# Another order of GpSimd's indirect DMAs among its scalings of attention probabilities

## What was changed

Only the text of GpSimd's list changes. No instruction is added or removed on any engine.

```diff
         POOL_ORDER = """
-            sl30:-1 st11:-2 gb4:-7 gd3:-4 gb7:-7 st2:-1 st1:-1 st8:-1 gd4:-4 st7:-2 st10 wl:-2 gd2:-4 gd6:-4 lv3:+1
-            gd5:-5 gb6:-7 lv4:+1 sl10:-1 rw5:+1 gb9:-6 gb8:-7 st6:-1 gb5:-6 gd7:-5 lv5:+1 gb10:-6 sl00:-1 sl01:-1
-            sl11:-1 gd9:-4 st5:+1 st0 rs:-2 gb3:-7 st9:-1 gb11:-6 st4:-1 gd1:-3 gb2:-6 gd0:-4 gd10:-4 gd8:-5 gb1:-6
-            rw4:+2 sl31 st3:-1 sl20 sl21 gb0:-6"""
+            sl30:-1 st2:-1 st11:-2 gd3:-4 gd5:-5 gb1:-7 wl:-2 lv3:+1 lv4:+1 sl10:-1 st1:-1 st7:-2 gd4:-4 gb9:-6 gb0:-7 rw5:+1 lv5:+1
+            sl00:-1 st8:-1 gd2:-4 gd7:-5 gb8:-6 gb4:-7 sl01:-1 st6:-1 gd6:-4 gb5:-6 gb7:-7 sl11:-1 st10 rs:-2 st9:-1 gd1:-3 gd9:-4 gd8:-5
+            gb10:-6 gb6:-7 rw4:+2 sl31 st5 st4:-1 gd0:-4 gb3:-6 sl20 st0 st3:-1 gd10:-4 gb11:-6 sl21 gb2:-6"""
```

## What the kernel has to compute

```python
def _L0_attn_ref(x, query_mat, key_mat, value_mat, linear_m1):
    ...
    w = jnp.einsum('bhtd,bhzd->bhtz', q, k) * d_k ** 0.5
    ...
    w = jnp.where(causal, w, -jnp.inf)
    w = jax.nn.softmax(w, axis=-1)
    o = jnp.einsum('bhtz,bhzd->bhtd', w, v)
    o = o.transpose(0, 2, 1, 3).reshape(o.shape[0], o.shape[2], -1)
    return jnp.einsum('btc,cz->btz', o, linear_m1)

def _L0_ffn_ref(x, ws1, bs1, ws2, bs2, We1, Be1, We2, Be2, Wr, br):
    ...
    shared = _gelu(x @ ws1 + bs1) @ ws2 + bs2
    aff = jax.nn.softmax(x @ Wr + br, axis=-1)
    vals, idx = jax.lax.top_k(aff, K)
    ...
    def step(acc, p):
        W1, B1, W2, B2, g = p
        h = _gelu(x @ W1 + B1)
        return (acc + g[..., None] * (h @ W2 + B2), None)
    routed, _ = jax.lax.scan(step, jnp.zeros_like(x), (We1, Be1, We2, Be2, gates_e))
    return shared + routed + x

xn = _layernorm(x, axis=-1)
x = x + _L0_attn_ref(xn, ...) + _L0_ffn_ref(xn, ...)
```

## The kernel as it stood

| what | value |
|---|---|
| time, median of 3 runs | 206.25 us (205.29 to 226.4) |
| the profiled execution: its span on the slowest core | 205.8 us |
| spans of the eight cores in it | 199.2 to 205.8 us |
| PE (TensorE matmul) busy | 189.6 us, 92% |
| DVE (VectorE), ACT (ScalarE) busy | 138.5 us, 67%; 134.5 us, 65% |
| POOL (GpSimd) busy | 104.0 us, 51% |
| the chain that ended last | PE 82%, DVE 11%, DMA 3%, ACT 2%, POOL 0% |
| scalings (L506), 64 | 50.2 us, mean 797 ns |
| scatters of rows (L521), 12 | 12.2 us, mean 1019 ns |
| gathers of expert weights (L530), 11 | 10.9 us, mean 992 ns |
| gathers of results (L537), 12 | 11.8 us, mean 982 ns |
| loads of tokens, each from issue to landing | median 2.8 us |

### Profiler output for the unedited kernel

The page is one execution under the profiler, slowest core; times in us unless marked ns, Lnnn a source line. Parts: engine busy times, 40 slices in busy tenths (PEclk is TensorE's granted clock), DMA queues, the critical chain, the costliest instruction groups (busy, mean ns, idle before and its releaser), DMA issues.

```text
span 205.8 us, 3960 instructions; the slowest of 8 cores (199.2 to 205.8 us)
## 1 busy us (share of the span) xinstructions
PE 189.6 (92%) x1449; PEld 146.1 (71%) x1449; DVE 138.5 (67%) x354; ACT 134.5 (65%) x298; POOL 104.0 (51%) x131
## 2 busy tenths in 40 slices
PE   7499887699999999999999699999999999999891
PEld 2378665468768788787897478978787777777560
DVE  0746779968777762777656756568746788679642
ACT  2358564939957863878686657788767774885210
POOL 7354700598899470130077747235150689895400
PEclk9969999969999999999999889999999999999999
DMA  4700999901103233611343133221003110110001
GB/s 125 251 38 1 292 277 327 297 29 41 38 16 101 77 107 98 209 76 54 102 128 107 51 110 97 77 102 29 26 0 130 28 35 19 50 29 0 0 5 51
DMA packets 9171, 18.68 MB, mean 91 GB/s; under 512 B 1728, under 2 KB 3680, under 8 KB 8896
## 3 DMA queue, kind: packets, MB, share of 16 engines
q1 hardware_dynamic: 7136, 14.93, 22.7%
q0 software_dynamic: 1296, 3.02, 5.3%
q10 hardware_dynamic: 720, 0.48, 0.7%
HBM read 11.87 MB, written 6.55 MB: 90 GB/s over the span
## 4 chain that ended last, share of the span: by engine, by line
PE 82%; DVE 11%; DMA 3%; ACT 2%; issue 1%; POOL 0%; DVEq 0%
PE ring L663 18%; PE o_ps L685 17%; PE scores L650 15%; PE ring L754 6%; PE ring L767 5%; PE ring L617 3%; PE ring L612 3%; DMA x_sb<-x 3%; PE ring L741 2%; PE ring L613 2%; DVE w_raw L1181 2%; DVE probs L1026 2%; PE ring L626 2%; PE ring L628 1%; PE ring L627 1%; DVE turned L1035 1%
## 5 line engine op out<-in xcount | busy, mean ns | idle before, releaser
L506 POOL TENSOR_SCALAR probs<-probs,row_inv 128x1024 f32<-128x1024 f32 (+3 forms) x64 | 50.2, 797 | 47.0 <-DVE row_inv L1031 46.5
L1026 DVE CUSTOM_DVE_ANT_0 probs<-scores,mask 128x1024 f32<-128x1024 f32 (+3 forms) x64 | 50.6, 818 | 16.9 <-PE scores L650 16.4
L885 ACT ACTIVATE probs<-probs,neg_max 128x1024 f32<-128x1024 f32 (+3 forms) x64 | 52.7, 824 | 9.5 <-DVE neg_max L1026 9.5
L663 PE MATMUL ring<-ident,probs 128*128 128x128 f32 x320 | 44.2, 281 | 1.7 <-ACT turned L855 1.6
L663 PEld LDWEIGHTS ring<-ident,probs 128*128 128x128 f32 x320 | 35.9, 142 | 10.1 <-issue 3.9
L685 PE MATMUL o_ps<-turned,v_all 128*64 128x256 f32 (+1 forms) x384 | 38.1, 348 | 0.0
L650 PE MATMUL scores<-k_parts,q_parts 64*128 64x512 f32 (+1 forms) x288 | 35.2, 377 | 2.6 <-DVE neg_max L1026 2.6
L855 ACT ACTIVATE turned<-ring 128x512 f32<-128x512 f32 x40 | 23.0, 596 | 18.8 <-PE ring L663 15.2
L1035 DVE COPY turned<-ring 128x512 f32<-128x512 f32 x40 | 26.7, 684 | 10.9 <-PE ring L663 10.9
L650 PEld LDWEIGHTS scores<-k_parts,q_parts 64*128 64x128 f32 x288 | 24.9, 189 | 11.8 <-issue 6.7
L685 PEld LDWEIGHTS o_ps<-turned,v_all 128*64 128x64 f32 x384 | 23.9, 137 | 9.6 <-issue 2.7
(11 more groups left out here) (152 smaller groups left out, 260.2 us busy)
## 6 DMA issues: line engine op xcount, KB each, us to landing
w_ring<-w SPq DMA_DIRECT2D x7, 514.0 KB, 7.8
tokens<-xs SPq DMA_DIRECT2D x10, 256.0 KB, 2.8
xs<-w_ring SPq DMA_DIRECT2D x2, 1024.0 KB, 10.2
ys<-xn SPq DMA_DIRECT2D x7, 256.0 KB, 3.4
ys<-third_result SPq DMA_DIRECT2D x3, 256.0 KB, 2.0
xs<-w_ring SPq DMA_DIRECT2D x1, 640.0 KB, 12.0
w_raw<-wv SPq DMA_DIRECT2D x2, 256.0 KB, 6.9
w_raw<-wm SPq DMA_DIRECT2D x1, 512.0 KB, 4.6
```

What stands on the lines that cost most here:

```text
L506: nc.gpsimd.tensor_scalar(at, at, row_inv[:, pair % 2, i:i + 1], 1.0, ALU.mult, ALU.mult).then_inc(scaled[s], 1)
L663: last = nc.tensor.transpose(bank(*key)[:, b * P:(b + 1) * P], probs_of(pair, s, h)[:, j * P:(j + 1) * P], ident[:, :])
L885: nc.scalar.activation(probs_of(pair, s, h), probs_of(pair, s, h), ACT.Exp, bias=neg_max[:, pair % 2, i:i + 1], scale=-1.0, accum_out=row_ ...
L1026: nc.vector.tensor_tensor_reduce(probs_of(pair, s, h), score_bank(s, h), mask[:, T - width:T], -1.0, -2 * NEG, ALU.add, ALU.min, neg_max[: ...
```

## Expected

The prediction took TensorE, busy 92% of the span, to bound the kernel. Losses of 0.7 + 0.4 to 1.1 + 0.8 us made 1.9 to 2.6 us, giving 208.5 us, with a range of 205.6 to 211.6.

## Timing with the edit

New time over old: 1.0079, so slower.

The kernel became slower by 0.8%: 207.2 us in the median of 20 runs (206.0 to 209.18) against 205.38 us before (20 runs, 204.39 to 226.4), ratio 1.0079 with a 95% interval of 1.0058 to 1.0099. Ratios here leave out the few runs in which several cores were slowed down together, such as the one of 226.4 us. The profiled execution spans 206.2 us on its slowest core, core 1.

What follows compares the result with a forecast made beforehand.

Steps and rivals of the forecast that it cites:

- What bounds the kernel: Whole span: TensorE bounds it, busy 92%, with GpSimd in none of its waits between pairs, so earlier scalings gain nothing.
- The scatters: From the first scaling at 41.60 us: two scatters move behind it, all that follows ends some 1.6 us later.
- the near turns of pair 0: Last near scaling of pair 0 ends at about 54.5 us, TensorE wants it at 53.8: 0.7 us lost.
- The forecast for the tokens: Last scatter moves to about 67.6 us, its token load lands about 71.7, TensorE turns tokens at 70.59: 1.1 us or less lost.
- The residual: Around the turning of tokens: it ends 1.4 us later too and holds ScalarE up there.
- The results: At the end: near scalings of pair 6 end at about 183.6 us, last gather a microsecond later; 0.8 us, once.
- The weights: Gathers of expert weights: each still lands before its use; 0 us.
- The strongest way to the other side: New VectorE and ScalarE rhythm removes the 1.6 us wait at 115 us and low clock after; new waits under 1 us; about 204.5 us.
- The clock: TensorE's granted clock fell after short waits before (0.92 in the mean, 100 to 120 us); new waits may repeat it.
- The sum: Whole kernel: losses of 0.7, 0.4 to 1.1 and 0.8 us make 1.9 to 2.6 us; 208.5 us predicted.

## Review

### Why the prediction was right in sum and wrong in two steps

**The outcome and its main cause.** The time rose from 205.38 to 207.2 us in the medians; the ratio of 1.0079 makes it 1.6 us. The cause of the loss is GpSimd's displaced scatters, for which TensorE waits, by way of the scalings behind them and of the tokens: moved alone to their new places they took the kernel from 205.78 to 208.42 us (ratio 1.0141). The results' new places alone cost a further 0.46% (206.49 us). Against that, the weights' new places alone made it 1.44% faster (202.68 us). The three parts sum to +0.43%, the whole measured +0.79% (0.58 to 0.99); with the parts' own intervals of 0.46, 0.24 and 0.20% either way the two agree, though an effect of the parts on each other of some tenths of a per cent would not be seen.

**What bounds the kernel** was right. TensorE is busy 92% of the span before and after. GpSimd is at work for 104.0 and 105.8 us, half of the span; it counts by when its pieces end, and, as it turned out, by what it does to others.

**The scatters: right in kind, too small (the first step that failed).** A turn is TensorE's transpose of scaled probabilities; it waits for all four scalings of its kind, far or near, of a pair of heads. The prediction had 0.7 us at the near turns of pair 0 and 0.4 to 1.1 us for tokens, and nothing at the far turns. Measured alone the part cost about 2.9 us. The near turns waited 0.6 us and the tokens 0.33 to 1.35 us, near the forecast, though three cores of the kernel before already waited 0.5 us for the near turns. What was left out are the far turns of pair 0. Moving two scatters between the far scalings ends these later, and TensorE waited for them 0.5 us on cores whose clock had been low just before and 1.8 us on cores at full clock. The estimate was made on one core whose granted clock was low around 42 us (0.73 from 40 to 44 us, 0.93 in the mean over the first 50 us), so that TensorE reached the turns late and seemed to have no need of them sooner. With the last scatter put back ahead of the lowering of the output weights, no core waited for tokens and the kernel still took 208.04 us, so the displaced scatters in front carry most. The forecast for the tokens was right in mechanism: the last scatter was issued at 65.09 us on the slowest core, had landed at 67.44, the token load took 3.9 us more where 2.8 us was put in, and TensorE waited 1.61 us. The residual (input and normalised input added, behind these scalings), forecast to end later and to hold ScalarE up, held it up for 0.76 us on that core. The Trainium skill, page "DMA: Bandwidth & Descriptors", section "Anatomy of one DMA — SWDGE (gpsimd) path", fits a DMA from GpSimd by 2.0 us plus its bytes at 436 GB/s; for these 64 KB that is an estimate of 2.15 us, and the trace agrees to 0.2 us: it has 2.35 us.

**The results: right.** For the results' gathers at their new places 0.8 us was forecast, about 0.9 us was measured with this part alone (ratio 1.0046, interval 1.0022 to 1.007), through a wait of 1.14 to 1.18 us on all cores for the last near scaling of pair 6.

**The weights: the second step that failed.** For the gathers of expert weights, "each gather still lands before its use; 0 us" looked at the landing of the gathers alone, and that much held, but for a wait of up to 0.72 us ahead of the experts' matmuls near 125 us on some cores, for which the profile names no releaser. It missed what the old row of four weight gathers did to others. In the kernel before, the four cores of one die got TensorE's signals late while the row was issued: VectorE started on scores 1.2 us after they had ended, ScalarE on turned tiles 1.7 us after, and TensorE then waited 1.62 to 1.91 us for them. On one of the four it waited another 0.87 us near 122 us, behind a row of three. As the slowest core sets the time, the whole kernel paid. With the weights' gathers apart these waits are gone, the time falls from 205.78 to 202.68 us, and the medians of the dies are 200.3 and 199.3 us, where they were 203.6 and 199.5 us. A memset of 0.11 us between the gathers left their pace at about 1.25 us, the wait at 1.57 to 1.86 us and the time at 205.58 against 205.77 us. So the late signals go with four gathers that follow each other at this pace, and not with two DMAs standing side by side in the list; a pace between 1.25 and 1.71 us was not measured.

**The strongest way to the other side**, by which the kernel would take about 204.5 us, had named this very wait at 115 us and the low clock after it. Both did go away, though not by a new rhythm of VectorE and ScalarE. It was weighed as an unlikely outcome of the whole, when it was a part of it: in all three kernels with the weights' gathers apart the wait is gone. What it costs beyond the wait is seen in the busy times by stretch of core 2 before (stretch, length, busy time of each engine, granted clock, DMA share, GB/s):

```profile
112.00:116.00 4.00, 2.38 (x21) 1.77 (x17) 2.01 (x5) 1.63 (x4) 2.39 (x3) 1.00 0.35 99
116.00:118.00 2.00, 2.00 (x15) 1.49 (x15) 1.43 (x3) 2.00 (x6) 1.80 (x4) 0.72 0.00 0
118.00:120.00 2.00, 2.00 (x14) 1.78 (x11) 1.23 (x5) 0.94 (x3) 1.70 (x2) 0.50 0.16 47
120.00:122.00 2.00, 2.00 (x18) 1.54 (x18) 1.38 (x4) 2.00 (x4) 1.02 (x2) 0.92 0.27 84
```

TensorE was busy 2.38 of 4 us, and then the granted clock was 0.72, 0.50 (the lower level, 1.2 of 2.4 GHz) and 0.92. That is 0.56 + 1.00 + 0.16 = 1.7 us of work lost after 1.6 us of waiting. Core 3 had both too; cores 0 and 1 had the wait without the fall.

**The clock.** The prediction had warned that new waits may bring a fall of the clock. A fall came on three of the eight cores: after the change the clock of cores 1, 3 and 7 was at the lower level for 3.4 us near 80 us, after waits for tokens of 1.61, 0.38 and 0.80 us, and cores 1 and 7 are the two slowest. Cores 2 and 4 waited 0.63 and 1.08 us there without a fall, so the length of the wait alone does not tell; that the waits brought the falls is likely, as no core of the kernel before has one there, but no run shows it by itself.

**The sum.** 208.5 us was forecast and 207.2 us measured, inside the range and on the side that was forecast. The forecast counted from the 206.25 us then known and so meant some 2.3 us; 1.6 us was measured. That the size came out near is luck, as two errors cancel: the scatters cost more than was allowed for them (2.9 us against 1.1 to 1.8), and the weights gave back 3 us that stood in no term of the sum.

### What to carry to other kernels

Before DMAs are spread between other work of their issuing engine, find for each what waits for it, and for each piece of work behind it who waits for that. DMAs that fill idle time must stay in it, and the last of a set on which a load hangs must not move behind long work: with only these scatters put back, the same change was 1% faster than before (203.8 us) instead of 0.8% slower. The fastest kernel measured has the weights' gathers alone in their new places (202.68 us).
Where an engine waits for another that had itself been idle, look at when the work before it ended: a signal that comes over a microsecond after it is a cost of what ran at that time, here a row of indirect DMAs. And look at margins on a core at full clock too: here TensorE waited 1.8 us on such cores for what cost 0.5 us on those with a low clock just before.

### What the runs showed of the hardware

Four indirect DMAs in a row on GpSimd made TensorE's semaphore signals late on the four cores of one die and on none of the other die. Worked out from the semaphore records, as the signal's time less the end of its matmul, the largest lateness on each core of that die (over 0.3 us is told; the cores are 0 to 3 in the kernel before, 4 to 7 with the memsets):

```
row                                    kernel before      with memsets in the row of four
three scatters, near 48 us             none to 1.1 us     none to 2.2 us
two scatters, near 61 us               none to 0.6 us     none to 0.6 us
four weight gathers, near 110 us       2.6 to 2.9 us      2.6 to 2.9 us
three weight gathers, near 120 us      none to 1.1 us     none to 1.1 us
twice three result gathers, near 165   none to 1.4 us     none to 1.6 us
three result gathers, near 176 us      0.3 to 2.0 us      0.7 to 1.7 us
other die, all rows                    none               none
```

With the weights alone one by one, the lateness near 110 and 120 us was gone and the rows of scatters and of results kept theirs; in the whole change, and in the kernel with the scatters put in time, which still has three of them in a row near 38 us and two near 61 us, no core showed any. Some signals of the late die have no record, and their lateness is not known: 4 to 12 on each of its cores in the kernel before, 16 to 18 of some 250 in the whole change, on cores 4 to 7, against none on the other die. So a "none" can hide late ones; for those of the whole change TensorE had no wait near 110 to 122 us. Both dies have been the late one in different executions. The Trainium skill, page "TensorE: Matmul & The Clock Gate", section "The cost: per-tile semaphore tail", says that when the matmuls of several tiles of the array each increment a semaphore, the increments serialize at some 26 ns each; for the scores, made on two tiles, the trace agrees on undisturbed cores, with 0.03 to 0.04 us between the two signals, but in the row of four gathers on core 2 it was 1.40 us. Why one die alone is hit, and what holds the signals up, stays open: the gathers' number in a row, their pace and their bytes were not varied one by one.
